# Attention on one Trainium2 core: the third product of each key tile takes 128 weight columns instead of 64

## The chip, the cores and the metric

The kernel runs on one core of a Trainium2 chip. The metric is device time in microseconds (us), median of three runs. Five engines matter: TensorE (PE; PEld is its weight load), VectorE (DVE), ScalarE (ACT), GpSimd (POOL), and SyncE (SP), which issues most DMAs.

## The reference, cut to what matters

Two layers over 2048 nodes of 256 features: graph attention, then a mixture of experts. Only the attention is touched.

```
x = x + gnn(layernorm(x), adj)        # 8 heads, key width 64, 2048 nodes
x = x + ffn(layernorm(x))             # 16 experts, top 2, and a shared one
def gnn(n, adj):
    keys, queries, values = (einsum('nj,hjk->hnk', n, W) for W in (Wks, Wqs, Wvs))
    atts = einsum('hqk,hmk->hqm', queries, keys) / 8
    atts = softmax(atts - 1e16 * (1 - max(adj, eye)), axis=-1)
    return einsum('hqm,hmk,hko->qo', atts, values, Wo)
```

## The kernel before, in words

The attention is worked off in pairs of query tiles: 256 queries of one head against all 2048 keys. There are 8 pairs per head (`PAIRS`) and 64 in all (`LAST`); one step `n` of every engine's program belongs to one pair, and steps 3 to 58 run in a loop over heads. Each engine walks its own ordered list, written by hand: `plan` for TensorE, `scalar_plan` and `vector_plan` for ScalarE and VectorE. In what follows c is `n % 8`.

In a step TensorE does four S items (scores of one query tile against 1024 keys: four f32r matmuls of 512 columns, L495 and L496), sixteen PV items (one key tile of 128 keys each, for the pair two steps back, L514 to L516), and one W item (the pair three steps back times Wo: six f32r matmuls of 256 columns, L439 to L441). The order in most steps is S, 4 PV, S, 4 PV, W, S, 4 PV, S, 4 PV. With c = 7 two K items (queries and keys of the next head, twelve matmuls of 512 columns each) are put in, one before and one after the last S.

The data goes round like this. VectorE adds the mask to the scores out of PSUM and takes the row maximum (L661), and from two of these the bias (L666). ScalarE takes the exponential of 2048 columns (X, L566) and writes its f16 high part (H, L577). VectorE writes the f16 low part (L, L673). SP transposes both parts by DMA into `turned` (`turn`, L289), 512 KB a call, four calls a pair. TensorE reads them as the moving operand of PV. Its sum, in PSUM bank `pos[m % 2]`, is split into `oh` (E, ScalarE, L581) and `ol` (E, VectorE, L682), which W waits for; W's result is scaled by ScalarE (L589) and added by GpSimd (L402). Three PSUM slots of 1024 columns go round among S, K and W, so TensorE can be up to three such items ahead. `parts` holds one pair, `turned` two.

At a head's end the K items go through ScalarE (L554, L555) and VectorE (L644, L647), and GpSimd copies both halves of `kh` and `kl` by DMA (L256); the next head's S waits for these copies.

The values of a head are kept in `v` as three bf16 parts, whose sum is the float32 value. GpSimd makes them (`split_v`): four quarters of four key tiles each, for a new head in the step with c = 1, each as soon as the last PV with the old quarter is over (`s_v_used`, `s_pv_half`, `s_pv`).

A PV item is three bf16 by f16 matmuls of 256 columns into the same PSUM tile `o`. The first and the third use 128 weight columns, parts one and two of the values side by side, so that rows 0 to 63 of `o` gather part one's product and rows 64 to 127 part two's. The second uses only the 64 columns of part three and adds to rows 0 to 63. `Wo` lies twice in `woh` and `wol`, once per half of the rows, so W adds up the halves of `o`.

Of the kernel before, what the change touches and what calls it, by code (L numbers as in the profile page):

```python
# [9 lines left out]
ALU = mybir.AluOpType  # L10
# [4 lines left out]
BF16 = mybir.dt.bfloat16  # L15
# [5 lines left out]
P = 128  # L21
# [4 lines left out]
def f32(ap):  # L26

    return ap.bitcast(F32)


def attention_block(nc, sem, xacc, stats, mv, ident, x, adj, Wks, Wqs, Wvs, Wo):


    N, D = x.shape
    H, _, DK = Wks.shape
    NT = N // P
    J = D // P
# [11 lines left out]
    QT = NT // 4  # L49
    WAYS = 2  # L50

    with ExitStack() as ctx:
        def sb(name, shape, dt=F32):
            return ctx.enter_context(nc.sbuf_tensor(name, shape, dt))
# [7 lines left out]
        kh = sb("kh", [P, N], F32R)  # L62
        kl = sb("kl", [P, N], F32R)
        q = sb("q", [P, N], F32R)
        v = sb("v", [P, NT, 3 * DK], BF16)
        pr = sb("pr", [P, 4, N])
        parts_at = nc.sbuf_base
        parts = sb("parts", [P, 4, 2, SLOT_W], F16)
# [4 lines left out]
        wh = sb("wh", [P, J, 2, DK], F32R)  # L73
        wl = sb("wl", [P, J, 2, DK], F32R)
        raw_v = sb("raw_v", [P, NT, DK])
        rest_v = sb("rest_v", [P, QT, DK])
        raw_o = sb("raw_o", [P, D])
        woh = sb("woh", [P, D], F32R)
        wol = sb("wol", [P, D], F32R)
# [32 lines left out]
        s_v = sem("s_v")  # L112
# [18 lines left out]
        s_turned = [[[sem(f"s_turned{a}{j}{half}") for half in range(2)] for j in range(2)] for a in range(2)]  # L131
        s_pv_half = sem("s_pv_half")
        s_pv = sem("s_pv")
        s_oh = sem("s_oh")
        s_ol = sem("s_ol")
        s_rinv = sem("s_rinv")
# [175 lines left out]
        def _(pool):  # L312
# [31 lines left out]
            def split_v(part, raw, before):  # L344


                ts = slice(part * QT, (part + 1) * QT)
                first, second, third = (v[:, ts, i * DK:(i + 1) * DK] for i in range(3))
                pool.tensor_copy(first, raw).then_inc(s_v, 1)
                pool.wait_ge(s_v, before + 1)  # L350
                pool.tensor_tensor(rest_v[:, :, :], raw, first, ALU.subtract).then_inc(s_v, 1)
                pool.wait_ge(s_v, before + 2)
                pool.sem_inc(s_pool_tick)
                pool.tensor_copy(second, rest_v[:, :, :]).then_inc(s_v, 1)
                pool.wait_ge(s_v, before + 3)
                pool.sem_inc(s_pool_tick)
                pool.tensor_tensor(third, rest_v[:, :, :], second, ALU.subtract).then_inc(s_v, 1)

            zero = dict.fromkeys(PER, 0)
            split_qk(0, zero)  # L360
# [3 lines left out]
            pool.tensor_copy(wvh[:, :], wv_raw).then_inc(s_wv, 1)  # L364
            pool.wait_ge(s_wv, 1)
            pool.tensor_tensor(wvl[:, :], wv_raw, f32(wvh[:, :]), ALU.subtract).then_inc(s_wv, 1)
            for t in range(TC, NT):
                diagonal(t)
            split_wo(0, zero)
            for part in range(4):  # L370
                ts = slice(part * QT, (part + 1) * QT)
# [52 lines left out]
        def _(pe):  # L424
            pe.wait_ge(s_ident, 2)
            for g in range(NT // TC):
                if g >= 2:
                    pe.wait_ge(s_lnl, g - 1)
                for t in range(TC):
                    pe.wait_ge(s_xn, g * TC + t + 1)  # L430
                    for j in range(J):
                        last = pe.transpose(slots[g % 2][:, j * CQ + t * P:j * CQ + (t + 1) * P],
                                            early[:, g % 2 * TC + t, j * P:(j + 1) * P], ident[:, :])
# [9 lines left out]
            def slot(n, it, off):  # L443

                k = SLOT[n, it]
                if k >= NS:
                    pe.wait_ge(s_free[k % NS], k // NS + off["buf"])
                return slots[k % NS]

            def step(n, off):  # L450
                for it in plan(n):
                    kind = it[0]
                    if kind == "K":
                        a = it[1]
                        o = slot(n, it, off)
                        if a == 0:
                            pe.wait_ge(s_wqk, 2 * ((n + 1) // PAIRS + 1) + off["head2"])
                        for b in range(2):
                            for j in range(J):
                                cols = slice((2 * a + b) * CQ, (2 * a + b + 1) * CQ)  # L460
                                last = triple(o[:, b * CQ:(b + 1) * CQ], wh[:, j, :, :], wl[:, j, :, :],
                                              xhT[:, j, cols], xlT[:, j, cols], j == 0, j == J - 1)
                        last.then_inc(s_slot, 1)
                        if a == 1:

                            pe.wait_ge(s_slot, SLOT[n, it] + 1 + off["slot"])
                            pe.sem_inc(s_wqk_used)
                    elif kind == "V":
                        t = it[1]
                        if t == 0:  # L470
                            pe.wait_ge(s_wv, 2)
                        if t >= WAYS:
                            pe.wait_ge(s_vcopied, t - WAYS + 1)
                        nodes = slice(t * P, (t + 1) * P)
                        for j in range(J):
                            cols = slice(j * H * DK, (j + 1) * H * DK)
                            last = triple(pos[t % WAYS][:, :], xhT[:, j, nodes], xlT[:, j, nodes],
                                          wvh[:, cols], wvl[:, cols], j == 0, j == J - 1)
                        last.then_inc(s_vall, 1)
                    elif kind == "S":  # L480
                        _, jt, half = it
                        o = slot(n, it, off)
                        if jt == 0 and n % PAIRS == 0:

                            k = SLOT[max(n - 1, 0), ("K", half)]
                            pe.wait_ge(s_free[k % NS], k // NS + 1 + off["buf"])
                            if n == 0:
                                pe.wait_ge(s_copied_first[half], 32)
                            else:
                                pe.wait_ge(s_copied[half], 32 * (n // PAIRS) + off["copies"])  # L490
                        first = (n % PAIRS * 2 + jt) * P
                        qt = q[:, first:first + P]
                        for b in range(2):
                            cols = slice((2 * half + b) * CQ, (2 * half + b + 1) * CQ)
                            pe.matmul(o[:, b * CQ:(b + 1) * CQ], qt, kh[:, cols], start=True, stop=False)  # L495
                            last = pe.matmul(o[:, b * CQ:(b + 1) * CQ], qt, kl[:, cols], start=False, stop=True)  # L496
                        last.then_inc(s_slot, 1)
                    elif kind == "PV":
                        m, kt = n - 2, it[1]
                        half = kt // HK  # L500
                        o = pos[m % 2][:, 0:PQ]
                        if kt == 0:
                            if m == 0:
                                pe.wait_ge(s_vcopied, NT)
                            if m >= 2:
                                pe.wait_ge(s_ol, m - 1 + off["pair"])
                        if kt % QT == 0 and m % PAIRS == 0:

                            pe.wait_ge(s_v, 16 * (m // PAIRS) + 4 * (kt // QT + 1) + off["v"])
                        if kt % HK == 0:  # L510
                            for jt in range(2):
                                pe.wait_ge(s_turned[m % 2][jt][half], 16 * (m // 2 + 1) + off["turn"])
                        high, low = (turned[:, m % 2, half, c, kt % HK, :] for c in range(2))
                        pe.matmul(o, v[:, kt, 0:2 * DK], high, start=(kt == 0), stop=False)  # L514
                        pe.matmul(o[0:DK, :], v[:, kt, 2 * DK:3 * DK], high, start=False, stop=False)  # L515
                        last = pe.matmul(o, v[:, kt, 0:2 * DK], low, start=False, stop=(kt == NT - 1))  # L516
                        if kt == HK - 1:
                            last.then_inc(s_pv_half, 1)
                        elif kt == NT - 1:
                            last.then_inc(s_pv, 1)  # L520
                        elif kt % QT == QT - 1 and m % PAIRS == PAIRS - 1:
                            last.then_inc(s_v_used, 1)
                    elif kind == "W":
                        m = n - 3
                        o = slot(n, it, off)
                        pe.wait_ge(s_ol, m + 1 + off["pair"])
                        if m % PAIRS == 0:
                            pe.wait_ge(s_wo, 2 * (m // PAIRS + 1) + off["head2"])
                        for j in range(2):
                            cols = slice(j * P, (j + 1) * P)  # L530
                            last = triple(o[:, j * D:(j + 1) * D], oh[:, cols], ol[:, cols], woh[:, :], wol[:, :], True, True)
                        last.then_inc(s_slot, 1)
                        if m % PAIRS == PAIRS - 1:
                            pe.wait_ge(s_slot, SLOT[n, it] + 1 + off["slot"])
                            pe.sem_inc(s_wo_used)
# [836 lines left out]
```

## Time and profile before

| | us |
|---|---|
| runs: median (lowest, highest) | 1265.24 (1259.79, 1266.34) |
| the profiled execution, its own time | 1265.26 |
| its span in the trace | 1263.5 |
| TensorE matmul busy | 1149.0 (91%) |
| TensorE weight load busy | 661.0 (52%) |
| VectorE busy | 929.2 (74%) |
| ScalarE busy | 718.1 (57%) |
| GpSimd busy | 336.7 (27%) |
| mean granted TensorE clock | 0.948 |

The attention takes about the first 1010 us, and its steps with PV items lie from 99.8 us on. The experts' stage follows. Busy shares are averages over all stages; in the attention's steady part each engine must be read within one step. Matmul records overlap: a record is longer than the distance to the next start, so distances between starts are what counts.

### The profile page before, as it was taken

Reading aid. Unit: us, or ns where it says so; the run is one execution under the profiler, and the core shown is the slowest. Engines: PE = TensorE matmul, PEld = TensorE weight load, DVE = VectorE, ACT = ScalarE, POOL = GpSimd, SP = SyncE. Lnnn points to the kernel's source line nnn. Section 1 sums busy time; section 2 is a strip of 40 time slices with the busy share of each in tenths; the row PEclk is TensorE's granted clock in tenths of the full one; section 3 lists DMA queues with packets and bytes.
Section 4 is the critical chain, followed back from the end, with each engine's and each line's share of the span. In section 5 each row is a group of like instructions: output and inputs, shape, how many; then the busy total and the mean of one; then the engine's idle time right before and its main releaser. Section 6 shows DMA issues by size and latency. Waiting matters only on the chain. (4 is left out here: it accounts for less than half of the span.)

```text
span 1263.5 us, 19636 instructions
## 1 busy us (share of the span) xinstructions
PE 1149.0 (91%) x5700; PEld 661.0 (52%) x5700; DVE 929.2 (74%) x1705; ACT 718.1 (57%) x969; POOL 336.7 (27%) x403
## 2 busy tenths in 40 slices
PE   3849999999999999999999999999999975999991
PEld 2724555555555455555555554555555463777760
DVE  6468768776877777687768777776877348888885
ACT  2445757666675766667666757666676331444440
POOL 3140114011411321150114113211500141247761
PEclk8969999999999999999999999999999856999996
DMA  9977978886897789788968978897889579213336
GB/s 150 183 157 133 184 143 155 175 162 133 166 188 151 151 157 182 143 157 168 170 136 166 185 151 154 154 183 142 158 153 163 104 185 329 88 55 101 102 88 220
DMA packets 574779, 196.58 MB, mean 156 GB/s; under 512 B 543184, under 2 KB 566416, under 8 KB 574480
## 3 DMA queue, kind: packets, MB, share of 16 engines
q1 hardware_dynamic: 565776, 171.94, 67.3%
q0 software_dynamic: 8960, 24.13, 9.3%
q8 instruction: 19, 0.31, 0.1%
q14 instruction: 24, 0.20, 0.1%
HBM read 51.32 MB, written 14.68 MB: 52 GB/s over the span
## 5 line engine op out<-in xcount | busy, mean ns | idle before, releaser
L661 DVE CUSTOM_DVE_ANT_0 pr<-slot,mask 128x1024 f32<-128x1024 f32 x256 | 312.3, 1221 | 180.6 <-PE slot L496 160.3
L673 DVE SCALAR_TENSOR_TENSOR parts<-pr,parts 128x1024 f16<-128x1024 f32 x256 | 307.4, 1242 | 7.9 <-ACT parts L577 7.7
L515 PE MATMUL po<-turned,v 128*64 128x256 f16 x1024 | 305.7, 299 | 0.0
L566 ACT ACTIVATE pr<-pr,nbias 128x2048 f32<-128x2048 f32 x128 | 256.4, 2003 | 79.7 <-DVE nbias L666 71.2
L514 PE MATMUL po<-turned,v 128*128 128x256 f16 x1024 | 283.8, 277 | 17.7 <-DMA turned<-parts 17.7
L516 PE MATMUL po<-turned,v 128*128 128x256 f16 x1024 | 291.3, 285 | 0.0
L577 ACT ACTIVATE parts<-pr 128x1024 f16<-128x1024 f32 x256 | 256.7, 1047 | 22.1 <-DMA turned<-parts 17.0
L402 POOL TENSOR_TENSOR xacc<-xacc,y 128x512 f32<-128x512 f32 x64 | 82.9, 1295 | 582.5 <-ACT y L589 582.5
L495 PE MATMUL slot<-kh,q 128*128 128x512 f32 x512 | 220.4, 431 | 9.6 <-PE slot L441 4.7
L515 PEld LDWEIGHTS po<-turned,v 128*64 128x64 bf16 x1024 | 109.0, 106 | 196.3 <-issue 167.6
L496 PE MATMUL slot<-kl,q 128*128 128x512 f32 x512 | 205.3, 401 | 0.0
L516 PEld LDWEIGHTS po<-turned,v 128*128 128x128 bf16 x1024 | 97.9, 96 | 124.7 <-issue 2.9
L589 ACT ACTIVATE y<-slot,rinv 128x256 f32<-128x256 f32 x128 | 53.6, 471 | 175.7 <-PE slot L441 175.7
L514 PEld LDWEIGHTS po<-turned,v 128*128 128x128 bf16 x1024 | 100.7, 98 | 86.7 <-issue 85.0
L495 PEld LDWEIGHTS slot<-kh,q 128*128 128x128 f32 x512 | 100.6, 196 | 26.7 <-issue 6.0
L496 PEld LDWEIGHTS slot<-kl,q 128*128 128x128 f32 x512 | 99.3, 194 | 12.4
L1046 PE MATMUL ps_h<-w,xT 128*128 (+1 forms) x256 | 96.3, 500 | 0.0
L1095 ACT ACTIVATE sg<-gg,acts 128x192 f32<-128x192 f32 x64 | 29.1, 455 | 83.4 <-DVE gg L1301 80.8
L1064 PE MATMUL ps_y<-w,teT 96*128 (+1 forms) x256 | 66.4, 382 | 0.0
L973 POOL DMA_INDIRECT expert_results<-yo,give x48 | 48.0, 1001 | 43.6 <-DVE yo L1313 33.2
L962 POOL DMA_INDIRECT xn<-expert_rows,take x48 | 48.0, 999 | 32.4 <-issue 23.0
L439 PE MATMUL slot<-woh,oh 128*128 128x256 f32 x128 | 43.1, 337 | 14.3 <-DVE ol L682 14.3
(168 smaller groups left out, 1272.0 us busy)
## 6 DMA issues: line engine op xcount, KB each, us to landing
w<-in_L_ffn_expert_w_dram SPq DMA_DIRECT2D x16, 384.0 KB, 10.1
mask<-in_adj_dram POOLq DMA_DIRECT2D x4, 1024.0 KB, 28.5
v_all<-turned SPq DMA_DIRECT2D x4, 1024.0 KB, 10.4
turned<-parts SPq DMA_TRANSPOSE x256, 4.5
raw_v<-v_all SPq DMA_DIRECT2D x7, 512.0 KB, 3.8
kh<-kh POOLq DMA_DIRECT2D x14, 256.0 KB, 2.8
kl<-kl POOLq DMA_DIRECT2D x14, 256.0 KB, 2.8
w<-in_L_ffn_expert_w_dram SPq DMA_DIRECT2D x16, 192.0 KB, 10.5
```

The costliest lines, as they stand in the source:

```text
L402: pool.tensor_tensor(xt, xt, y[:, :, :], ALU.add).then_inc(s_add, 1)
L495: pe.matmul(o[:, b * CQ:(b + 1) * CQ], qt, kh[:, cols], start=True, stop=False)
L496: last = pe.matmul(o[:, b * CQ:(b + 1) * CQ], qt, kl[:, cols], start=False, stop=True)
L514: pe.matmul(o, v[:, kt, 0:2 * DK], high, start=(kt == 0), stop=False)
L515: pe.matmul(o[0:DK, :], v[:, kt, 2 * DK:3 * DK], high, start=False, stop=False)
L516: last = pe.matmul(o, v[:, kt, 0:2 * DK], low, start=False, stop=(kt == NT - 1))
L566: act.activation(pr[:, i, :], pr[:, i, :], ACT.Exp, bias=nbias[:, i:i + 1], scale=EXP_SCALE, accum_out=rsum[:, m % 2, j:j + 1]).then_inc(s ...
L577: act.activation(parts[:, u % 4, 0, :], pr[:, (2 * m + j) % 4, cols], ACT.Copy, scale=LIFT).then_inc(s_high, 1)
L661: dve.tensor_tensor_reduce(pr[:, i, cols], slots[k % NS][:, :], mask[:, qt, cols], 1.0, -3.0e38, ALU.add, ALU.max, mx[:, i, half:half + 1] ...
L673: dve.scalar_tensor_tensor(parts[:, u % 4, 1, :], pr[:, (2 * m + j) % 4, cols], LIFT, parts[:, u % 4, 0, :], ALU.mult, ALU.subtract).then_ ...
L1046: last = pe.matmul(ps_h[b][:, 0:HID], xT[:, b, j, :], w1[:, e, j, :], start=(j == 0), stop=(j == J - 1))
L1064: last = pe.matmul(ps_y[b][:, 0:D], teT[:, b, j, :], w2[:, e, j, :], start=(j == 0), stop=(j == JI - 1))
```

## The change: what it does

`v` is laid out by couples of key tiles, in seven blocks of 64 columns: A1 A2 A3 0 B3 B1 B2, where A is the even and B the odd tile and the digit is the part. The middle block is zero, set once by GpSimd with a new `memset` on a new semaphore `s_zero_v`, for which TensorE waits once, ahead of the first PV. Every PV item now has three matmuls with 128 weight columns and 128 output rows: the even tile's third part is loaded as [A3 0], the odd tile's as [0 B3]. The first and third matmul take [A1 A2] or [B1 B2], adjacent as before. Part three of the odd tiles thus goes to rows 64 to 127 of `o`, which W adds up all the same. `split_v` writes the same 256 elements per partition and instruction to strided places, and `rest_v` gets a fourth dimension. Number and order of all other instructions stay.

```diff
-        v = sb("v", [P, NT, 3 * DK], BF16)
+        v = sb("v", [P, NT // 2, 7, DK], BF16)
...
-                ts = slice(part * QT, (part + 1) * QT)
-                first, second, third = (v[:, ts, i * DK:(i + 1) * DK] for i in range(3))
+                ts = slice(part * QT // 2, (part + 1) * QT // 2)
+                first, second, third = v[:, ts, 0:6:5, :], v[:, ts, 1:7:5, :], v[:, ts, 2:5:2, :]
+                raw = raw.rearrange("p (t s) k -> p t s k", s=2)
...
             pool.tensor_tensor(wvl[:, :], wv_raw, f32(wvh[:, :]), ALU.subtract).then_inc(s_wv, 1)
+            pool.memset(v[:, :, 3, :], 0.0).then_inc(s_zero_v, 1)
             for t in range(TC, NT):
                 diagonal(t)
...
                             if m == 0:
                                 pe.wait_ge(s_vcopied, NT)
+                                pe.wait_ge(s_zero_v, 1)
...
-                        pe.matmul(o, v[:, kt, 0:2 * DK], high, start=(kt == 0), stop=False)
-                        pe.matmul(o[0:DK, :], v[:, kt, 2 * DK:3 * DK], high, start=False, stop=False)
-                        last = pe.matmul(o, v[:, kt, 0:2 * DK], low, start=False, stop=(kt == NT - 1))
+                        pair_at, third_at = ((0, 2), (5, 3))[kt % 2]
+                        two = v[:, kt // 2, pair_at:pair_at + 2, :].rearrange("p s k -> p (s k)")
+                        third = v[:, kt // 2, third_at:third_at + 2, :].rearrange("p s k -> p (s k)")
+                        pe.matmul(o, two, high, start=(kt == 0), stop=False)
+                        pe.matmul(o, third, high, start=False, stop=False)
+                        last = pe.matmul(o, two, low, start=False, stop=(kt == NT - 1))
```

## Rows read from the trace of the kernel before

**Rows 1.** Groups by line, 280 to 900 us: count; busy, mean ns; idle before, releaser

```profile
L515 PE MATMUL po<-turned,v 128*64 128x256 f16 x676 | 200.7, 297 | 0.0
L515 PEld LDWEIGHTS po<-turned,v 128*64 128x64 bf16 x676 | 71.8, 106 | 127.9 <-issue 108.4
L516 PEld LDWEIGHTS po<-turned,v 128*128 128x128 bf16 x676 | 64.6, 96 | 81.5
```

**Rows 2.** Timeline of matmuls, two PV items in a step: start us, length us

```profile
455.22 0.39 PE L495 MATMUL slot<-kh,q 128*128 128x512 f32 x1
455.45 0.39 PE L496 MATMUL slot<-kl,q 128*128 128x512 f32 x1
...
456.12 0.28 PE L516 MATMUL po<-turned,v 128*128 128x256 f16 x1
456.24 0.27 PE L514 MATMUL po<-turned,v 128*128 128x256 f16 x1
456.44 0.30 PE L515 MATMUL po<-turned,v 128*64 128x256 f16 x1
456.67 0.28 PE L516 MATMUL po<-turned,v 128*128 128x256 f16 x1
456.79 0.27 PE L514 MATMUL po<-turned,v 128*128 128x256 f16 x1
```

**Rows 3.** Timeline of weight loads in the same stretch

```profile
456.13 0.10 PEld L514 LDWEIGHTS po<-turned,v 128*128 128x128 bf16 x1
456.44 0.11 PEld L515 LDWEIGHTS po<-turned,v 128*64 128x64 bf16 x1 [0.21 <-issue]
456.67 0.10 PEld L516 LDWEIGHTS po<-turned,v 128*128 128x128 bf16 x1
```

**Rows 4.** Timeline of matmuls: a W item, and the same S item one step later

```profile
461.39 0.28 PE L439 MATMUL slot<-woh,oh 128*128 128x256 f32 x1
461.51 0.28 PE L440 MATMUL slot<-woh,ol 128*128 128x256 f32 x1
...
461.74 0.40 PE L495 MATMUL slot<-kh,q 128*128 128x512 f32 x1
...
475.04 0.39 PE L495 MATMUL slot<-kh,q 128*128 128x512 f32 x1
```

**Rows 5.** Timeline of GpSimd: first key copies at the first and last head's end

```profile
174.05 0.57 POOL L256 DMA_DIRECT2D kh<-kh  x1 [5.29 <-ACT kh L554]
...
870.61 0.54 POOL L256 DMA_DIRECT2D kh<-kh  x1 [5.23 <-ACT kh L554]
```

**Rows 6.** Windows: stretch, length, PE, PEld, DVE, ACT, POOL, PEclk, DMA, GB/s

```profile
461.50:475.00 13.50, 13.50 (x74) 7.14 (x73) 10.35 (x17) 9.19 (x11) 1.28 (x1) 1.00 0.85 160
...
420.00:422.00 2.00, 2.00 (x12) 1.06 (x11) 0.76 (x1) 0.84 (x2) 0.83 (x1) 1.00 1.13 211
```

**Rows 7.** Timeline of VectorE: two of its waits within a step

```profile
459.17 1.23 DVE L661 CUSTOM_DVE_ANT_0 pr<-slot,mask 128x1024 f32<-128x1024 f32 x1 [0.98 <-PE slot L496]
...
466.16 1.23 DVE L661 CUSTOM_DVE_ANT_0 pr<-slot,mask 128x1024 f32<-128x1024 f32 x1 [1.91 <-PE slot L496]
```

**Rows 8.** DMA issues of the page: count, KB each, median us to landing

```profile
turned<-parts SPq DMA_TRANSPOSE x256, 4.5
raw_v<-v_all SPq DMA_DIRECT2D x7, 512.0 KB, 3.8
kh<-kh POOLq DMA_DIRECT2D x14, 256.0 KB, 2.8
```

**Rows 9.** Groups by line, 280 to 900 us, at six heads' ends

```profile
L439 PE MATMUL slot<-woh,oh 128*128 128x256 f32 x86 | 28.9, 336 | 9.4 <-DVE ol L682 9.4
L644 DVE TENSOR_TENSOR kl<-slot,kh 64x1024 fp32r<-64x1024 f32 x12 | 14.7, 1227 | 38.5 <-ACT kh L554 38.5
```

**Rows 10.** Timeline of GpSimd: a refill's first cast, a gap at the start

```profile
315.92 0.40 POOL L349 CAST v<-raw_v 128x256 bf16<-128x256 f32 x1 [9.57 <-PE po L516]
...
34.94 1.02 POOL L327 TENSOR_SCALAR_AFFINE_SELECT mask<-mask 128x128 int8<-128x128 int8 x4 [3.37 <-DMA mask<-in_adj_dram]
```

**Rows 11.** Timeline of matmuls after a wait, at the lower clock

```profile
111.32 0.41 PE L439 MATMUL slot<-woh,oh 128*128 128x256 f32 x1
111.53 0.41 PE L440 MATMUL slot<-woh,ol 128*128 128x256 f32 x1
...
112.39 0.63 PE L496 MATMUL slot<-kl,q 128*128 128x512 f32 x1
112.81 0.63 PE L495 MATMUL slot<-kh,q 128*128 128x512 f32 x1
```

More of the change, by code:

```diff
@@ L75, in attention_block @@
         raw_v = sb("raw_v", [P, NT, DK])
-        rest_v = sb("rest_v", [P, QT, DK])
+        rest_v = sb("rest_v", [P, QT // 2, 2, DK])
         raw_o = sb("raw_o", [P, D])
@@ L133, in attention_block @@
         s_pv = sem("s_pv")
+        s_zero_v = sem("s_zero_v")
         s_oh = sem("s_oh")
@@ L344, in split_v @@
             def split_v(part, raw, before):
-                ts = slice(part * QT, (part + 1) * QT)
-                first, second, third = (v[:, ts, i * DK:(i + 1) * DK] for i in range(3))
+                ts = slice(part * QT // 2, (part + 1) * QT // 2)
+                first, second, third = v[:, ts, 0:6:5, :], v[:, ts, 1:7:5, :], v[:, ts, 2:5:2, :]
+                raw = raw.rearrange("p (t s) k -> p t s k", s=2)
                 pool.tensor_copy(first, raw).then_inc(s_v, 1)
                 pool.wait_ge(s_v, before + 1)
-                pool.tensor_tensor(rest_v[:, :, :], raw, first, ALU.subtract).then_inc(s_v, 1)
+                pool.tensor_tensor(rest_v[:, :, :, :], raw, first, ALU.subtract).then_inc(s_v, 1)
                 pool.wait_ge(s_v, before + 2)
                 pool.sem_inc(s_pool_tick)
-                pool.tensor_copy(second, rest_v[:, :, :]).then_inc(s_v, 1)
+                pool.tensor_copy(second, rest_v[:, :, :, :]).then_inc(s_v, 1)
                 pool.wait_ge(s_v, before + 3)
                 pool.sem_inc(s_pool_tick)
-                pool.tensor_tensor(third, rest_v[:, :, :], second, ALU.subtract).then_inc(s_v, 1)
+                pool.tensor_tensor(third, rest_v[:, :, :, :], second, ALU.subtract).then_inc(s_v, 1)
             zero = dict.fromkeys(PER, 0)
```

## The prediction

> **What bounds the kernel now.** I read the page's slices first: TensorE is at nine tenths in nearly all of the attention. A busy TensorE need not be at its peak, so I went to the groups by line in the steady part, 280 to 900 us, and then to the timeline of single matmuls. In the groups the weight load of L515, the 64-column one, has 127.9 us of idle time before it, 108.4 us of it put down to issue [rows 1], and its 64 columns take 106 ns where the 128 columns of L516 take 96 ns [rows 1]. The timeline says what the idle time is: the load of L514 at 456.13 starts 0.11 us before its matmul at 456.24, while the matmul of L516 is still running, but the load of L515 starts at 456.44, together with its own matmul and 0.20 us after L514's [rows 2, 3]. From L514 to L515 are 0.20 us, from L515 to L516 0.23 us, from L516 to the next L514 0.12 us, and a whole PV item takes 456.79 - 456.24 = 0.55 us [rows 2]. Only the last of the three distances is that of a hidden load. W's matmuls, all of 128 columns and 256 wide too, follow each other at 0.12 us as well (461.39 to 461.51), though their f32 loads are longer [rows 4].
>
> A normal step takes 475.04 - 461.74 = 13.30 us, and TensorE is busy in all of it [rows 4, 6]. In the same 13.5 us VectorE is busy 10.35 us, ScalarE 9.19 us and the DMA engines have a share of 0.85 [rows 6]; VectorE waits for TensorE's scores, 0.98 and 1.91 us in one step [rows 7]. So TensorE sets the step, by the spacing of its instructions. A head takes (870.61 - 174.05) / 6 = 116.1 us [rows 5], of which six steps of about 13.4 us leave 35.7 us for the two at a head's end (c = 7 and c = 0).
>
> **The third product.** If its load is hidden like that of L514, the item takes 3 x 0.117 = 0.35 us instead of 0.55 us: 0.20 us less, 16 times a step 3.2 us, and 1024 times 205 us. I take 0.20 us. The bounds: nothing or 0.01 us per item (106 less 96 ns) if the load stays exposed, 0.20 us if it is hidden. The trace shows no zero block and no [A3 0] load, but the even tile's and odd tile's loads are 128 adjacent bf16 columns like L514's and L516's, so rows of exactly this form speak for the high end.
>
> What the trace shows here is that a 128-column load over all rows does overlap a matmul in flight (456.13 before 456.24) [rows 2, 3]. The Trainium skill, page "TensorE: Matmul & The Clock Gate", Part 3, "The mechanism", says that loads overlap matmuls in flight only when their row groups differ. All of these loads use all row groups, so by that rule the new load would be as exposed as the old one and nothing would be gained: about 1255 us. The trace disagrees with it for L514, and I give it the chance of the rival below that has the same outcome. The same page, "Weight-path perf modes", says that loads of 128 non-FP32 columns go through a fast path; 96 ns for 128 columns beside 106 ns for 64 agrees with that, and no run here shows it apart.
>
> **What is late next.** TensorE's packed step is 13.3 - 3.2 = 10.1 us. VectorE's is 10.35 us in 13.5, so 10.2 in 13.3 [rows 6]. A step's four transposes are 4 x 512 KB = 2.10 MB (160 GB/s over 13.5 us is the same) and the engines move 211 GB/s in a burst [rows 6]: 9.9 us. ScalarE needs 9.1 us. So three resources stand within 0.3 us of one another, and I expect VectorE, the longest, at about 10.6 us a step: 10.2 and 0.4 us lost in handing over, because the places where VectorE waits for a score, W waits for `ol` and PV waits for a transpose have no slack left. The loop L673, transpose (4.5 us to landing [rows 8]), PV, S, L661 is itself about 10.0 us long: 1.2 us for L673, 0.2 to issue, 4.5 to land, 1.4 for four PV items, 1.4 for S until VectorE starts, 1.4 for L661 with its bias. Bounds: 10.2 us if all of it meshes, 11.5 us if each hand-over costs some tenths and DMA bursts push one another.
>
> Normal steps that hold PV items: n = 3 to 6, six in each of the seven later heads, and n = 63, in all 47. 47 x (13.3 - 10.6) = 127 us.
>
> **A head's end.** VectorE's own work in those two steps is 2 x 10.2 us plus four operations of 1.23 us on K [rows 9], 25.3 us. Its waits are chains through TensorE, which get shorter only by the PV items in them. Following one: after the third S of c = 7, 4 PV items (1.4 us) and K (12 matmuls at 0.23 us [rows 2], 2.7 us) come before ScalarE's kh (1.0 us), while VectorE is done with the third score after 1.2 us: a wait of 2.7 us. The second K costs 1.3 us more. Then W with c = 0 waits for `ol`, which VectorE reaches only after its two L operations, and VectorE in turn waits for the second S behind W: 2.3 us. Together 31.6 us. Today these waits are there too: 38.5 us on kh for six heads, 6.4 us a head, and W's 9.4 us [rows 9]. TensorE will stand for about 3 us at that W, so I add 1.3 us for some matmuls at the lower clock (after the wait shown the 256-column ones follow at 0.21 us [rows 11]) and for GpSimd's refill beside VectorE: 32.9 us. 7 x (35.7 - 32.9) = 20 us. Bounds: 31.6 and 35.7 us, 29 and 0 us in all.
>
> **The DMAs beside the transposes.** With c = 3 the next head's `raw_v` (512 KB) and its small weights add about 3 us to 9.9 us in one step [rows 8]. That is over 10.6 us; some is caught up by the buffers. I charge 1 us a head, -7 us; bounds 0 and -15 us.
>
> **Start and tail.** Step 2 is held by mask work, and the tail's two steps of PV items alone wait for the last transposes; I take 4 us for both, bounds 0 and 10.
>
> **The small edits.** The memset is one GpSimd instruction in the stretch where it waits 3.37 us for the mask anyway [rows 10]; bounded by 3.4 us hidden, it costs nothing, and if it did outlast the wait, the later diagonals and VectorE's mask items would slip by the excess. TensorE's wait for it is over long before the first PV at 99.8 us. `split_v` writes in two strided runs instead of one: its four instructions a quarter wait for PV (9.57 us idle ahead of the first, which starts at 315.92 [rows 10]) and TensorE needs that quarter a whole step later. Even doubled, from 2.3 to 4.6 us a quarter, the last would be about 3 us late in one step a head, 20 us in all; I take nothing.
>
> **Sum.** 127 + 20 - 7 + 4 = 144 us. The profiled execution took 1265.3 us, its span and 1.8 us around it, the same as the median shown (1265.24). 1265.3 - 144 = 1121 us.
>
> **The rivals.**
> All engines mesh: the step falls to 10.2 us, 47 x 3.1 = 146, the heads' ends give 29 and the tail 4: 1086 us. For it: records of VectorE are very even. Against: three resources within 0.3 us.
> The transposes bind: at 11.3 us a step, 47 x 2.0 = 94, the heads' ends 14, tail 4: 1153 us. For it: 9.9 us a step at the burst rate, 93% of 10.6, before a head's copies and values (a head's further 1.8 MB, another 8.5 us). Against: the second transpose of a couple is taken up while the first flows, and a couple is done before VectorE has the next ready.
> The load stays exposed: 0 to 10 us, 1255 to 1265 us. For it: only a switch of shape is seen to expose it, so whether the 64 columns or the different weights in the same sum do it rests on one comparison. Against: L514's load, hidden behind L516 with the same weights' width, and W's, where the weights change each time [rows 4].
> Slower: TensorE, no longer the bound, waits in every step, and the clock falls to its lower level of 1.2 GHz. There 512 columns cost 0.42 us and 256 columns 0.21 us [rows 11], a step 16 x 0.42 + 54 x 0.21 = 18.1 us. From a third of the steps at this level on ((13.3 - 10.6) / (18.1 - 10.6) = 0.36) the change loses; at half of them 1265 + 47 x 1.05 - 24, near 1290 us. For it: the clock did fall after a wait of about 2 us. Against: with 10.1 of 10.6 us full, TensorE's waits within a step are tenths.
>
> **How the numbers follow.** Forecast 0.58, own range 1098 to 1140 us; all mesh 0.14; transposes 0.18; exposed 0.06; slower 0.04. The range goes from the meshing case to beyond the transposes' one: 1083 to 1168 us. This kernel's measurement can tell 0.5%. Faster by more than that: 0.93; within, a part of the exposed case and chance: 0.03; slower: 0.04.
>
> **What would show it.** Right: L514, L515 and L516 each 0.12 us after the last, no idle time before the load of L515, a normal step near 10.6 us, VectorE's waits on L496 mostly gone, TensorE idle for 0.3 to 0.5 us a step and 3 us at W with c = 0, the DMA share near 0.85 x 13.3 / 10.6 = 1.07 in a steady stretch. Wrong: L515 still 0.20 us behind L514 (the load's cause), a step of over 11.3 us with TensorE waiting on `turned` (the transposes), a granted clock well under 1.00 in steady windows, or more than 35.7 us at a head's end.

## The result and the profile after

The changed kernel takes 1154.97 us (median of four, 1154.53 to 1158.65) beside 1265.79 us for the kernel before on the same chip: a ratio of 0.914, 95% interval 0.911 to 0.917. The forecast was 1121 us with a range of 1083 to 1168: right in direction and inside that range, but 34 us too low, 15 us above the forecast's own range of 1098 to 1140, and nearer to the rival in which the transposes bind (1153 us) than to the forecast. The profiled execution of after is the longest of its four, 1158.65 us at a span of 1156.9.

The page of after, its busy row and the groups that answer to [rows 1] and to the rows of VectorE:

```profile
PE 955.5 (83%) x5700; PEld 730.3 (63%) x5700; DVE 956.9 (83%) x1705; ACT 718.6 (62%) x969; POOL 363.9 (31%) x404
...
L521 PE MATMUL po<-turned,v 128*128 128x256 f16 x1024 | 292.4, 286 | 86.4 <-DMA turned<-parts 76.5
L680 DVE SCALAR_TENSOR_TENSOR parts<-pr,parts 128x1024 f16<-128x1024 f32 x256 | 346.4, 1394 | 7.9 <-ACT parts L584 7.7
L522 PE MATMUL po<-turned,v 128*128 128x256 f16 x1024 | 290.0, 283 | 0.0
L522 PEld LDWEIGHTS po<-turned,v 128*128 128x128 bf16 x1024 | 104.2, 102 | 12.1
```

On the page before, the lines of the first product and of the low part were:

```profile
L673 DVE SCALAR_TENSOR_TENSOR parts<-pr,parts 128x1024 f16<-128x1024 f32 x256 | 307.4, 1242 | 7.9 <-ACT parts L577 7.7
L514 PE MATMUL po<-turned,v 128*128 128x256 f16 x1024 | 283.8, 277 | 17.7 <-DMA turned<-parts 17.7
```

L521, L522 and L523 are the three products of a PV item, L680 is VectorE's low part (L673 before). Three things are to be seen. The idle time ahead of the third part's load has nearly gone: 12.1 us in the whole run, where a stretch of 620 us had 127.9 us [rows 1]. The first product waits 76.5 us for `turned`, a wait of 17.7 us on the page before. And L680 has become slower, 1394 ns for what took 1242 ns, without any change to it.

The timeline of matmuls and of weight loads within one group of four items, for [rows 2, 3]:

```profile
457.43 0.27 PE L521 MATMUL po<-turned,v 128*128 128x256 f16 x1
457.54 0.27 PE L522 MATMUL po<-turned,v 128*128 128x256 f16 x1
457.65 0.27 PE L523 MATMUL po<-turned,v 128*128 128x256 f16 x1
457.76 0.27 PE L521 MATMUL po<-turned,v 128*128 128x256 f16 x1
...
457.43 0.10 PEld L522 LDWEIGHTS po<-turned,v 128*128 128x128 bf16 x1
457.54 0.10 PEld L523 LDWEIGHTS po<-turned,v 128*128 128x128 bf16 x1
457.65 0.10 PEld L521 LDWEIGHTS po<-turned,v 128*128 128x128 bf16 x1
```

Each load starts 0.11 us ahead of its matmul, while the matmul before it is running, and an item takes 0.33 us instead of 0.55 us. All 1024 loads of L522 in the trace start about 0.11 us ahead of their matmul.

To see where the time is in a head, I took from the timelines the starts of the W items and their distances. The column's c is that of the earlier W's step. Means in us over the seven rounds of eight steps that hold a head's end, each kernel's profiled run:

```
                    c=3    c=4    c=5    c=6    c=7    c=0    c=1    c=2    head
before             13.5   13.4   13.3   13.3   20.3   15.4   13.3   13.8   116.4
after              10.9   16.9    9.8   11.0   18.5   13.7   10.9   11.3   103.1
half_bytes (below) 10.2   10.1   10.2   10.0   18.6   13.8   11.0   10.6    94.5
```

Five distances fell by 2.3 to 3.5 us, and the two at a head's end (c = 7 and c = 0) by 1.7 to 1.8 us. One rose: with c = 4 a step takes 16.9 us where it took 13.4.

### The profile page after: what moved, and what is told of

Its sections match the earlier page's. It is cut to its first block and busy times, and to the rows that moved or that the text cites. A ratio compares the mean times of both kernels' runs of the same rounds, so it can differ in the third digit from the quotient of the medians.

```text
span 1156.9 us, 19637 instructions
## 1 busy us (share of the span) xinstructions
PE 955.5 (83%) x5700; PEld 730.3 (63%) x5700; DVE 956.9 (83%) x1705; ACT 718.6 (62%) x969; POOL 363.9 (31%) x404
## 3 DMA queue, kind: packets, MB, share of 16 engines
q0 software_dynamic: 8960, 24.13, 10.1%
## 5 line engine op out<-in xcount | busy, mean ns | idle before, releaser
L668 DVE CUSTOM_DVE_ANT_0 pr<-slot,mask 128x1024 f32<-128x1024 f32 x256 | 307.5, 1212 | 80.1 <-PE slot L499 63.0
L521 PE MATMUL po<-turned,v 128*128 128x256 f16 x1024 | 292.4, 286 | 86.4 <-DMA turned<-parts 76.5
L680 DVE SCALAR_TENSOR_TENSOR parts<-pr,parts 128x1024 f16<-128x1024 f32 x256 | 346.4, 1394 | 7.9 <-ACT parts L584 7.7
L522 PE MATMUL po<-turned,v 128*128 128x256 f16 x1024 | 290.0, 283 | 0.0
L523 PE MATMUL po<-turned,v 128*128 128x256 f16 x1024 | 289.3, 282 | 0.0
L405 POOL TENSOR_TENSOR xacc<-xacc,y 128x512 f32<-128x512 f32 x64 | 99.5, 1554 | 471.8 <-ACT y L596 471.8
L498 PE MATMUL slot<-kh,q 128*128 128x512 f32 x512 | 226.3, 442 | 15.1 <-DMA kl<-kl 10.3
L521 PEld LDWEIGHTS po<-turned,v 128*128 128x128 bf16 x1024 | 103.8, 101 | 176.1 <-issue 151.5
L499 PE MATMUL slot<-kl,q 128*128 128x512 f32 x512 | 209.6, 409 | 0.0
L498 PEld LDWEIGHTS slot<-kh,q 128*128 128x128 f32 x512 | 101.5, 198 | 35.4 <-DMA kl<-kl 11.2
L523 PEld LDWEIGHTS po<-turned,v 128*128 128x128 bf16 x1024 | 104.1, 102 | 15.7
L522 PEld LDWEIGHTS po<-turned,v 128*128 128x128 bf16 x1024 | 104.2, 102 | 12.1
L499 PEld LDWEIGHTS slot<-kl,q 128*128 128x128 f32 x512 | 102.1, 199 | 12.8
L969 POOL DMA_INDIRECT xn<-expert_rows,take x48 | 48.0, 1000 | 32.3 <-issue 22.9
## 6 DMA issues: line engine op xcount, KB each, us to landing
w<-in_L_ffn_expert_w_dram SPq DMA_DIRECT2D x16, 384.0 KB, 10.6
v_all<-turned SPq DMA_DIRECT2D x4, 1024.0 KB, 10.4
w<-in_L_ffn_expert_w_dram SPq DMA_DIRECT2D x16, 192.0 KB, 10.9
```

Source lines behind the costliest of these rows:

```text
L405: pool.tensor_tensor(xt, xt, y[:, :, :], ALU.add).then_inc(s_add, 1)
L521: pe.matmul(o, two, high, start=(kt == 0), stop=False)
L522: pe.matmul(o, third, high, start=False, stop=False)
L523: last = pe.matmul(o, two, low, start=False, stop=(kt == NT - 1))
L668: dve.tensor_tensor_reduce(pr[:, i, cols], slots[k % NS][:, :], mask[:, qt, cols], 1.0, -3.0e38, ALU.add, ALU.max, mx[:, i, half:half + 1] ...
L680: dve.scalar_tensor_tensor(parts[:, u % 4, 1, :], pr[:, (2 * m + j) % 4, cols], LIFT, parts[:, u % 4, 0, :], ALU.mult, ALU.subtract).then_ ...
```

## The experiments

**What exposes the load.** Two kernels ask for the cause of the gain. The first keeps the whole new layout and takes the old shape for the third product:

```diff
-third = v[:, kt // 2, third_at:third_at + 2, :].rearrange("p s k -> p (s k)")
-pe.matmul(o, third, high, start=False, stop=False)
+third = v[:, kt // 2, (2, 4)[kt % 2], :]
+pe.matmul(o[0:DK, :], third, high, start=False, stop=False)
```

> The changed kernel with everything of the change but one thing: seven blocks, zero block, memset and strided split stay, the third product takes 64 weight columns and rows 0 to 63 again. Theory (the 64-column shape exposes the load): back to the kernel before, 1260 to 1270 us, L514-like to L515-like distance 0.20 us, item 0.55 us. Rival (the layout in blocks itself brings part of the gain, for example by where the weights lie): clearly under 1255 us.

Measured: 1261.94 us beside 1264.06 us for before, ratio 0.998 (0.9955 to 1.0003): no difference, and an item takes 0.55 us again. So the blocks, the zero block, the memset and the strided split bring nothing and cost nothing that can be seen; all of the gain is in the third product's shape.

The second leaves the kernel before as it is but for the order of the products:

```diff
+if kt % QT == QT - 1:
+    for k_ in range(kt - QT + 1, kt + 1):
+        pe.matmul(o[0:DK, :], v[:, k_, 2 * DK:3 * DK], turned[:, m % 2, half, 0, k_ % HK, :],
+                  start=False, stop=False)
 pe.matmul(o, v[:, kt, 0:2 * DK], high, start=(kt == 0), stop=False)
-pe.matmul(o[0:DK, :], v[:, kt, 2 * DK:3 * DK], high, start=False, stop=False)
```

> The kernel before, with the four 64-column products of a quarter issued one after the other, once per four key tiles, not one per tile; same instructions, other order. Theory A (a load is exposed at a switch from the 128-column shape to the 64-column one): one switch per four tiles, the other three loads hidden at about 0.11 us, some 0.15 us saved three times a quarter, near 1160 to 1185 us, because VectorE then sets the step anyway. Theory B (every 64-column load is slow or exposed, whatever came before it): the four follow each other at 0.20 us, 1250 to 1270 us.

Measured: 1161.84 us, ratio 0.917 (0.914 to 0.920), inside theory A's range and within 0.6% of the changed kernel, with the 64-column form kept and every weight the same as before. Its timeline of matmuls and of weight loads (L518 and L519 are the 128-column products, L516 the 64-column one, here merged into one row of four; the first and the last of the four are shown once more by themselves):

```profile
434.12 0.27 PE L519 MATMUL po<-turned,v 128*128 128x256 f16 x1
434.33 0.62 PE L516 MATMUL po<-turned,v 128*64 128x256 f16 x4
434.33 0.30 PE L516 MATMUL po<-turned,v 128*64 128x256 f16 x1
434.68 0.27 PE L516 MATMUL po<-turned,v 128*64 128x256 f16 x1
434.88 0.28 PE L518 MATMUL po<-turned,v 128*128 128x256 f16 x1
...
434.33 0.36 PEld L516 LDWEIGHTS po<-turned,v 128*64 128x64 bf16 x4 [0.21 <-issue]
434.88 0.10 PEld L518 LDWEIGHTS po<-turned,v 128*128 128x128 bf16 x1 [0.20 <-issue]
```

The first 64-column matmul comes 0.21 us after a 128-column one. The first and the last of the four are 434.68 - 434.33 = 0.35 us apart, three distances of about 0.12 us, and the next 128-column matmul follows after 434.88 - 434.68 = 0.20 us. So theory A holds: neither the 64-column load nor its 110 ns is the cost, but the change of shape, which exposes a load in each direction, about 0.1 us going in and 0.1 us coming out. (With the weight columns the rows of the output change too, 128 to 64; the runs do not part these two.)

**The slow low parts of VectorE.** The timeline of after in a normal step, VectorE first, then GpSimd:

```profile
459.21 3.45 DVE L680 SCALAR_TENSOR_TENSOR parts<-pr,parts 128x1024 f16<-128x1024 f32 x2
...
465.18 2.35 DVE L680 SCALAR_TENSOR_TENSOR parts<-pr,parts 128x1024 f16<-128x1024 f32 x2
...
460.00 1.58 POOL L405 TENSOR_TENSOR xacc<-xacc,y 128x512 f32<-128x512 f32 x1 [7.21 <-ACT y L596]
```

Two low parts take 2.35 us, but 3.45 us when GpSimd's addition runs beside them, and the addition grows too, 1.58 us for 1.28. In the kernel before, the same addition started just after VectorE's low parts had ended, beside a score operation of 1.23 us, and neither was longer:

```profile
460.56 2.35 DVE L673 SCALAR_TENSOR_TENSOR parts<-pr,parts 128x1024 f16<-128x1024 f32 x2
463.02 1.23 DVE L661 CUSTOM_DVE_ANT_0 pr<-slot,mask 128x1024 f32<-128x1024 f32 x1
...
462.86 1.28 POOL L402 TENSOR_TENSOR xacc<-xacc,y 128x512 f32<-128x512 f32 x1 [11.34 <-ACT y L589]
```

I moved it back there, by a wait for VectorE's reciprocal, which comes after the two low parts:

```diff
+pool.wait_ge(s_rinv, min(n, LAST) + off["pair"])
 xt = xacc[:, m % PAIRS * 2:m % PAIRS * 2 + 2, :]
 pool.tensor_tensor(xt, xt, y[:, :, :], ALU.add).then_inc(s_add, 1)
```

> The changed kernel, GpSimd's addition into xacc (L402 of before) also waits for VectorE's reciprocal, which stands behind VectorE's two low-part operations of the step; so it no longer runs beside them. Theory (VectorE's low-part operation with both inputs in SBUF and GpSimd's addition exclude each other, which adds 1.1 us to each normal step and VectorE sets the step): the pair of low parts back from 3.4 to 2.35 us, step from 11.1 to 10.2-10.5 us, 1155 to 1115-1130 us. Rival (the transposes or TensorE set the step): the pair is shorter, but the step stays within 0.2 us of 11.1, 1148 to 1157 us.

Measured: 1139.97 us, ratio 0.903 (0.900 to 0.906). The direction is right and the pair is back to 2.35 us, as its timeline has it:

```profile
458.05 2.35 DVE L681 SCALAR_TENSOR_TENSOR parts<-pr,parts 128x1024 f16<-128x1024 f32 x2
...
460.56 1.30 POOL L406 TENSOR_TENSOR xacc<-xacc,y 128x512 f32<-128x512 f32 x1 [8.96 <-DVE rinv L686]
```

But 15 us were gained where I had expected 25 to 40, and the distances between W items say where. With c = 6 and c = 1, where VectorE never waits, they fell from 11.0 to 10.4 and from 10.9 to 10.6 us; with c = 3, 5 and 2 they are 10.9, 10.0 and 11.2 us, nearly what they were (10.9, 9.8 and 11.3). The five together average 10.6 us instead of 10.8, so the normal step moved no more than the rival allowed, though all low parts now average 1261 ns instead of 1394 ns. The largest part is the step with c = 4, 15.0 us instead of 16.9: 14 of the 17 us that the seven heads gained between the two profiled runs. There W waited 1.4 us a head for `ol` in the changed kernel and no longer does.

The Trainium skill, page "SBUF — State Buffer", "Who interferes with whom", has the rule: a VectorE instruction with two inputs in SBUF contends with a GpSimd instruction that reads SBUF, because its second input comes through a read interface that both share. L680 has both inputs in SBUF, and the 3.45 us agree. The score operation (L669 in add_late) reads PSUM and SBUF, and beside the addition it took 1.21 us, no more than alone.

**The step with c = 4.** SP issues the next head's five loads at the end of the step with c = 3, and the next transposes stand behind them in its queue. The timeline of after, SP and then TensorE:

```profile
433.35 0.54 SPq L244 DMA_DIRECT2D raw_qk<-in_L_gnn_Wqs_dram  x1
...
435.39 1.17 SPq L248 DMA_DIRECT2D raw_o<-in_L_gnn_Wo_dram  x2
436.81 34.22 SPq L290 DMA_TRANSPOSE turned<-parts  x12
...
442.05 0.37 PE L521 MATMUL po<-turned,v 128*128 128x256 f16 x1 [4.64 <-DMA turned<-parts]
```

The loads hold the queue for 3.5 us, and TensorE stands for 4.6 us. What follows is slow as well: in 438 to 441 us TensorE does nothing, and in 441 to 447 us its granted clock is 0.50, the level of 1.2 GHz. How much of the long step is owed to this lower clock no run here tells apart. The windows are: stretch, length, PE, PEld, DVE, ACT, POOL, PEclk, DMA, GB/s.

```profile
438.00:441.00 3.00, 0.00 (x0) 0.00 (x0) 2.89 (x6) 2.36 (x3) 0.00 (x0) 1.00 1.15 194
441.00:447.00 6.00, 4.95 (x20) 3.40 (x21) 1.42 (x4) 2.11 (x2) 0.00 (x0) 0.50 1.07 200
```

One kernel spreads the issues over SP's program, one takes them off SP altogether (both cut to the calls, the last written in words):

```diff
 # loads_spread, in SP's step
+if 3 <= n < LAST and c >= 3 and h < H - 1:
+    if c == 3: ... load_qk(sp, h + 1 + off["head"])
+    if c == 4: ... load_v(sp, h + 1 + off["head"])
+    if c == 6: ... load_wo(sp, h + 1 + off["head"])
 # loads_pool: the three calls with c == 3 stand in GpSimd's step, on semaphores of their own
```

> The changed kernel, the next head's loads on SP's queue spread out: queries' and keys' weights with c = 3 as now, values with c = 4, Wo with c = 6. Theory (3.2 us of issuing on SP delay the transposes behind them, TensorE stands 4.6 us and runs at the lower clock after it, once a head): most of 5 to 6 us a head goes, 7 times, 1155 to 1115-1130 us. Rival (the wait comes from the bytes, which have to be moved in any case): 0 to 2 us a head, 1140 to 1157 us.

> The changed kernel, all loads of the next head in one go with c = 3 as now, but issued by GpSimd and not by SP. It takes the issuing off SP's queue and leaves the bytes. Theory (3 us of the 6 us stall are SP's issuing, 3 us are bytes): 1155 to 1130-1140 us, the step with c = 4 at 13 to 14 us. Rival A (all of it is SP's issuing): under 1122 us. Rival B (all of it is bytes): 1150 us and more.

Measured: loads_spread 1132.77 us, ratio 0.896 (0.894 to 0.898); loads_pool 1141.04 us, ratio 0.901 (0.900 to 0.903). Against the changed kernel these are 22 and 14 us less. loads_spread is 3 us above my range, loads_pool 1 us above its own, and neither lies in a rival's range. With loads_spread the distance with c = 4 is 12.0 us (16.9 before the edit), but the next one, behind the values' load, is 12.8 us where it was 9.8. With loads_pool it is 12.0 us, under the 13 to 14 I had expected, but the one with c = 3 is 12.8 us where it was 10.9, and 4 us are lost behind the last W item.

The four distances with c = 3 to 6 add up to 48.7 us in the changed kernel, 45.7 us in loads_spread and 45.9 us in loads_pool; four plain steps of 10.8 us would be 43.2 us. Of the 5.5 us that a head's loads cost there, loads_pool gives back about half, which I put down to SP's issuing, and the other half stays though no load stands in SP's queue. That this half is the bytes is an inference here; both_v7 below bears on it.

**Both edits, and the loads cut smaller or moved.** The kernel both has the wait of add_late and the order of loads_spread; both_quarters cuts the values' load in four:

```diff
-if c == 4: ... load_v(sp, h + 1 + off["head"])
+if c in (4, 5): ... for part in (0, 1) if c == 4 else (2, 3): load_v(sp, h + 1 + off["head"], part)
```

> Both edits that gained, in one kernel: GpSimd's addition behind VectorE's low parts (add_late) and the next head's loads spread over SP's queue (loads_spread). If the two losses are independent, 15 and 22 us add up: 1155 to 1118 us, 1112 to 1124. Rival (they hide one another, as the step behind a late transpose is TensorE's and not VectorE's): 1126 to 1133 us.

> As both, and the values' load of 512 KB cut into four of 128 KB, two with c = 4 and two with c = 5; Wo stays with c = 6. Theory (what is left of the stall with c = 4 to 6, 3 us a head, is the load's bytes ahead of a transpose on the same DMA engines): 1 to 2 us a head less than both, 7 to 14 us. Rival (it is issuing time on SP, of which this has more): 0 to 10 us more than both.

Measured: both 1122.22 us, ratio 0.886 (0.885 to 0.888), inside my range: 33 us of the 37 us that the two bring singly. both_quarters 1135.65 us, ratio 0.898 (0.897 to 0.900): 13 us worse than both. My theory for it fell; smaller loads don't help. The rival had the sign, and the loss is 3 us beyond its range. That the three more issues a head on SP's queue are the cause is not shown: between the two profiled runs 8 us were lost, and only 5 of them in the seven heads that have loads (98.9 and 99.6 us a head).

Then the values' load went to the head's end, `if c == 7` for `if c == 4`:

> As both, but the values' load of 512 KB is issued with c = 7, one issue, instead of c = 4: there the two steps at a head's end take 31 to 33 us and hold 20 us of transposes and 5 us of key copies, so there is room on the DMA engines. Theory (a load costs what it pushes aside; 2 to 3 us a head of the steps with c = 4 and 5 are the values' bytes): 1122 to 1103-1112 us. Rival (it collides with the key copies, on which the next head's first score waits): the 18.5 us step grows by as much, 1118 to 1130 us.

Measured: 1116.56 us, ratio 0.883 (0.881 to 0.886). That is 5.7 us less than both in the medians, but the two intervals of the ratio overlap, and it is short of my range. The distances of its timeline show the load where it can hide: 11.7, 10.0 and 10.5 us with c = 4, 5 and 6 (both: 11.7, 12.1 and 10.2), and the 18.5 us step unchanged, so the rival (a collision with the key copies) is out. Between the two profiled runs a head falls from 98.9 to 96.8 us, within the 2 to 3 us that I had put on the values' bytes; the medians show less. It is the fastest version that computes everything, 38 us under the changed kernel.

**Do the transposes bind?** The last kernel is both with half the transposes' bytes. It leaves the low parts out, so that its result is not the layer's; the third product reads the high part once more, so that TensorE does as much as before:

```diff
-out_ = turned[:, p % 2, half, :, :, j * P:(j + 1) * P].rearrange("p c k n -> p (c k) n")
-sp.dma_start_transpose(out_, parts[:, u % 4, :, :].rearrange("p c n -> p (c n)"))
+out_ = turned[:, p % 2, half, 0, :, j * P:(j + 1) * P]
+sp.dma_start_transpose(out_, parts[:, u % 4, 0, :])
```

> As both, but only the f16 high parts are transposed (256 KB a call, not 512), and the third matmul of each PV item takes the high part too; the low part's product is left out of the result, all other instructions stay. Theory (VectorE's 10.2 us and the chain through it set the normal step, the transposes do not): normal steps stay within 0.3 us of those of both, the steps beside loads fall, 5 to 20 us less than both. Rival (the transposes, 9.9 us a step at the burst rate, set it): normal steps fall by 0.5 us and more, 30 us less than both, and VectorE's waits for TensorE vanish.

Measured: 1084.34 us, ratio 0.858 (0.856 to 0.859), 38 us less than both. That is above my range of 5 to 20 us and above the rival's 30 us. Its wait of L524, the first product of a PV item, for `turned` falls from 40.7 to 2.0 us in 280 to 800 us; these are the groups by line of both and then of half_bytes:

```profile
L524 PE MATMUL po<-turned,v 128*128 128x256 f16 x676 | 188.6, 279 | 41.0 <-DMA turned<-parts 40.7
L671 DVE CUSTOM_DVE_ANT_0 pr<-slot,mask 128x1024 f32<-128x1024 f32 x171 | 206.0, 1214 | 31.2 <-PE slot L502 30.9
```

```profile
L524 PE MATMUL po<-turned,v 128*128 128x256 f16 x712 | 197.4, 277 | 2.1 <-DMA turned<-parts 2.0
L671 DVE CUSTOM_DVE_ANT_0 pr<-slot,mask 128x1024 f32<-128x1024 f32 x178 | 213.3, 1213 | 19.5 <-PE slot L502 19.4
```

The distances with c = 3 to 6 are then 10.2, 10.1, 10.2 and 10.0 us, all at VectorE's packed 10.2 us; with c = 4, 5 and 6 VectorE does not wait at all, so there it is the bound. In both the same four are 11.0, 11.7, 12.1 and 10.2 us, though the loads stand at the same places in both kernels. So the transposes' full bytes cost 0.2 to 2.0 us in these steps, most of it where a load goes beside them. With c = 2 the distance fell too, from 11.5 us (one head's was 14.3, the others' 11.0) to 10.6 us, but with c = 1 it rose from 10.4 to 11.0 us. In all the seven heads gained 31 us of the 42 us between the profiled runs; the rest lies ahead of the first W item and in the last head. VectorE's wait for scores did not vanish, as the rival had it, but fell from 30.9 to 19.4 us; nearly all that is left lies at the heads' ends (c = 0). Which part is bandwidth, which the landing time (3.1 us for half the bytes, 4.6 us for all) and which the time that a call holds SP's queue (1.2 and 2.2 us) this kernel doesn't tell apart, since it changes all three.

## Why the prediction was right and wrong

*The third product.* Right: 0.11 us for each of three products, an item 0.33 us. I had taken 0.20 us of gain and the chip gave 0.22 us. The rival "the load stays exposed" is refuted by 1024 hidden loads with all rows in use. They also disagree with the rule of the Trainium skill that the prediction cites beside it (page "TensorE: Matmul & The Clock Gate", Part 3, "The mechanism"). That only the switch of shape exposes a load was argued; layout64 and grouped64 show it.

*The normal step.* 10.6 us foretold. The distances with c = 3, 5, 6, 1 and 2 average 10.8 us. 47 steps give 47 x (13.3 - 10.8) = 118 us for 127 us. The size was about right, the reason was in part another. I gave 0.4 us to handing over and nothing to GpSimd's addition, which costs VectorE's low parts 4 x 0.15 = 0.6 us a step. The trace of before could have told it only indirectly, for there the addition fell beside score operations; the changed order of ends moved it on to the low parts. But add_late took this loss away and left 10.6 us, so of the 0.6 us that the step lies above VectorE's 10.2 us, only 0.2 us are owed to the addition. What the other 0.4 us are is not shown; with half the transposes' bytes the distances with c = 3 to 6 come down to 10.2 us.

*The head's end.* Right: 18.5 + 13.7 = 32.3 us for 32.9 us foretold, 35.7 us before. 7 x 3.4 = 24 us for 20 us.

*The loads beside the transposes.* This is the term that failed: "I charge 1 us a head, -7 us". The c = 4 distance is 16.9 us where plain steps have 10.8: 6.1 us a head, 7 x 5.1 = 36 us more than charged, even beyond the bound of -15 us. I had counted the load's bytes on the DMA engines and trusted the buffers. What I left out is the queue: five issues hold SP for 3.5 us ahead of the transposes, and TensorE, made to stand for 4.6 us, comes back at half its clock. By loads_pool this is about half of the loss. The other half is still there with the queue free, so the buffers did not catch the bytes either; and the bytes were counted a little low, for 512 KB and four weights of 64 KB are 3.7 us at 211 GB/s, not 3. Added to the forecast it gives 1121 + 36 = 1157 us, and 9 us less from normal steps and 4 us more from heads' ends leave 1162, for 1158.65 us in the profiled run. Start and tail, then, gave about 7 us, not 4. That the time stayed within 1083 to 1168 us is owed to a range drawn wide enough for the transposes' rival, and not to this term.

*The rivals.* "The transposes bind" came nearest in time, with 1153 us, and it is half true. half_bytes shows that they cost 38 us in both. But the loss in the changed kernel is not the even 11.3 us step of that rival; it is above all one long step a head. The slower rival, the lower clock, had the right effect in the wrong measure: the granted clock over 280 to 900 us is 0.95 (0.99 in the kernel before), so by the two levels of 1.2 and 2.4 GHz the lower one holds for about 2 x 0.05 = 10% of the time, and not for a third of the steps.

*The small edits.* Memset, extra wait and strided split at nothing: layout64 agrees, -2 us with an interval that contains 0.

## What to carry to other kernels

Where products of fewer than 128 weight columns stand among full ones, look at the distances between matmul starts: if the narrow one's load starts only with its own matmul, either pad it to full width with zeros or issue the narrow ones in a row; both gave 8 to 9% here. When the bounding engine gets a quarter faster and the next are within a few per cent, don't price the new state by busy sums alone: walk the queue that feeds the next engine once around and count every issue on it and its bytes, also those that were free while the old bound covered them. And check which instructions will newly lie side by side; but read from the steps, not from the engine's busy time, what parting them brings.

## What the runs showed of the hardware that I had not expected

A change of shape between 128 x 64 and 128 x 128 weights exposes a load in both directions, about 0.1 us each; within a shape, 64-column bf16 loads hide as well as full ones (four matmuls start within 0.35 us).

VectorE's operation with two SBUF inputs and GpSimd's addition, 1.22 and 1.28 us alone, took 3.45 us for two and 1.58 us when side by side: VectorE lost 1.1 us on its two, beside an addition of 1.58 us. Over the whole kernel this made the low parts 39 us longer (307.4 to 346.4 us busy), and taking it away gained 15 us.

Cutting a 512 KB load in four, two pieces in each of two steps, made the kernel 13 us slower in the medians, about 0.7 us a head in the profiled runs; why is open.

Moving that load by three steps, to the head's end, took the distance with c = 5 from 12.1 to 10.0 us and lengthened nothing at the end (18.5 us).
